# One x1 buffer, a context tile every six pairs of heads, and o's second half at other pairs, in a pre-norm decoder layer

## The chip, the cores and the metric

The program runs on one core of a Trainium2 chip. The metric is the device time of one execution in microseconds (us). The core has five engines that run their own instruction streams and meet at semaphores: TensorE (PE in the profile; its weight loads are PEld), VectorE (DVE), ScalarE (ACT), GpSimd (POOL) and SyncE (SP), which here issues all DMAs. VectorE, ScalarE and TensorE reach the accumulator memory PSUM; all but SP compute on the on-chip memory SBUF. Each engine works strictly in its own program's order, so an instruction that waits holds up all behind it.

## What is computed

One decoder layer on x of 4 batches x 1024 tokens x 1024 features, in float32, cut from the reference:

```python
x = x + attention(layernorm(x))          # causal, 16 query heads, 2 key/value heads of 64
x = x + xattn(layernorm(x), ctx, mask)   # fp8 quantised x @ fp8 quantised ctx, per batch, plus mask
x = x + ffn(layernorm(x))                # 16 experts choose 256 tokens each, one shared weight matrix
```

In the second line both x and ctx are scaled by 448 over the largest magnitude of the whole tensor, rounded to fp8 and scaled back. So the largest magnitude of layernorm(x), over all tokens, must be known before the first product, and the kernel takes per token the mean, the variance, the maximum and the minimum of x1, the result of the first line, while that is made.

## The kernel before, in words

The 4096 tokens are 32 **tiles** of 128 (t = 0 to 31). Eight tiles make a batch (t = 0 to 7 is batch 1, and so on; the code counts b from 0), and tile i = t % 8 of a batch attends to i + 1 blocks of 128 keys. Tiles with i = 0 to 3 are **narrow**, those with i = 4 to 7 **wide**. The 16 heads of a tile are worked as 8 **pairs** p = 0 to 7 (256 pairs in all, numbered t * 8 + p). A unit g is one pair in a narrow tile and one head in a wide tile. Float32 accuracy is had from products of float16 high and low halves, three for each product.

For a unit TensorE waits until its probabilities are there, makes the scores of unit g + 2 (L764 to L767), transposes unit g's probabilities (L795 narrow, L799 wide) in two parts c = 0 and 1, each of which waits until VectorE is through with the same part of unit g - 1, does its share of projection work (`fill`, L848), and last the product with the values of unit g - 1 (L807 to L809). ScalarE takes exponentials of unit g + 1 (L1074), then copies the transposed probabilities scaled, as the high half pT (`prob_high`, L1088 wide and L1083 narrow), and evacuates o (`evacuate_o`, L1096). VectorE finds the maximum of unit g + 2's scores (`row_max`, L1441 and L1444, ebias, in narrow tiles, L1448 in wide ones) and then makes the low half of pT (`prob_low`, L1464, L1458).

**Projection work** on TensorE is handed out in steps by `tile_groups` (L371): for each group of 8 steps it names the pairs it is spread over. There are q, k and v of tokens to come, and the output projection of the tile before, in two halves ("o", 0) and ("o", 1) (L832 to L834). A group's end is followed by its evacuation: ScalarE and VectorE split q or k into halves (L1045 to L1057, L1398, L1408), VectorE adds an o group onto x1 (`residual`, L1485). Wide tiles of the last batch have only the two o groups, over pairs 1 to 3 and 4 to 6.

**o** of a tile is split into halves c = 0 (pairs 0 to 3) and c = 1 (pairs 4 to 7): `o_high` on ScalarE (L1107), `o_low` on VectorE (L1476), then two DMA transposes on SP (`transpose_o`, L506) into oT, which the projection reads. o_high of c = 0 stands at pair 5 in narrow and at pair 4 in wide tiles; that of c = 1 at pair 1 of the next tile in narrow tiles and at pair 0 in wide ones, in wide tiles between evacuate_o and the second prob_high of the pair.

**x1** has two buffers of 4 KB a partition, for even and odd tiles. `load_x1` fetches x of tile t in tile t, for the residual in tile t + 1; `store_x1(t - 1)` follows late in tile t. Its statistics (halves, thirds, mean, keep, extremes) come in tile t + 2: at pair 1 two bn_stats, at pairs 2, 3, 4 one third each (a maximum and a minimum over 342 columns), at pair 3 the mean, at pair 4 its copy and the extremes, which count x1_max. Those of tiles 30 and 31 come after the loop.

**A context tile** (128 rows of ctx, 32 of them) is quantised beside the attention of batches 2 to 4: SP loads it, ScalarE scales it (`scale_ctx`), VectorE makes a rounding constant (`ctx_magic`, L1531), POOL does three instructions (L1861, L1863, L1869), SP stores it and loads the next. `contexts` (L446) gives each tile of t = 8 to 31 one, and two to the wide tiles of batches 2 and 3. The steps stand at pairs 1, 2 and the end of the tile, those of a second one at pairs 5, 6 and the end. POOL's program also has, in each tile of batches 1 to 3, first an inverse root (L1849 to L1852) that waits for a VectorE step of pair 2, for the layernorm of x in the batch to come. VectorE's work at the end of a pair stands in `extras` (L1544), ScalarE's too (L1136).

SP's loop (L566 on) goes once a tile through transpose_o of c = 1, the loads for magnitudes in batch 1, x1's load, the transposes of x, transpose_o of c = 0, x1's store, then the store and load of the context tile.

After the loop the last values, the output projection and the statistics of tile 31 are followed by the scales of the second part; that part (from about 1700 us on) isn't changed.

## Time and profile before

| what | value |
|---|---|
| median of 3 runs | 2236.82 us (2234.87 to 2237.62) |
| profiled execution | 2237.15 us, of which the span, first to last instruction, is 2235.4 us |
| mean granted clock of TensorE | 0.977 of full speed |
| busy | TensorE 93%, VectorE 81%, ScalarE 59%, POOL 19% |

"Busy" is the share of the span in which an engine has an instruction under way. TensorE's matmuls overlap, so its share is not that of its peak; where it matters, the starts of successive matmuls are read. A wait is put down to what ended it. The rows read for the prediction stand in the section after next.

### The profile page before, as it was taken

What the parts mean: (1) busy time and instruction counts of PE and PEld (TensorE: products, weight loads), DVE (VectorE), ACT (ScalarE), POOL (GpSimd) and SP (SyncE); (2) the same over time, 40 slices, a digit from 0 to 9 for tenths busy, and PEclk for the clock granted to TensorE, in tenths of its full rate; (3) what the DMA queues carried; (4) which work ended last, traced back from release to release, by engine and by line L of the source; (5) the groups of instructions that cost most, each with busy time, mean ns of one, the idle gap of its engine ahead of it and who ended that gap; (6) DMA issues with size and microseconds to landing.
All of it is one profiled execution on the core that took longest, in us unless ns stands there. A gap on an engine that the chain in (4) does not pass through costs nothing.

```text
span 2235.4 us, 45986 instructions
## 1 busy us (share of the span) xinstructions
PE 2074.4 (93%) x18402; PEld 1279.1 (57%) x18402; DVE 1817.4 (81%) x3572; ACT 1322.1 (59%) x2866; POOL 423.2 (19%) x313
## 2 busy tenths in 40 slices
PE   4978999998999999889999988999995999999997
PEld 3545566665565666646566664666772455555543
DVE  7657988987788888778888876779997999994569
ACT  5455667766576777666777756578883444442111
POOL 0000000001213432231143232212210000002059
PEclk9989999999999999999999999999998999999999
DMA  7024443323332232224222221225215456530087
GB/s 284 1 80 109 105 105 89 92 78 77 82 104 63 77 83 71 77 63 118 67 77 77 77 62 48 56 69 161 64 52 170 146 181 200 153 110 38 1 293 271
DMA packets 212807, 230.68 MB, mean 103 GB/s; under 512 B 162032, under 2 KB 162160, under 8 KB 212592
## 3 DMA queue, kind: packets, MB, share of 16 engines
q1 hardware_dynamic: 212592, 227.73, 34.7%
q8 instruction: 145, 2.38, 0.4%
q14 instruction: 70, 0.57, 0.1%
HBM read 130.17 MB, written 59.77 MB: 85 GB/s over the span
## 4 chain that ended last, share of the span: by engine, by line
PE 43%; DVE 30%; ACT 10%; issue 8%; DMA 2%; POOL 0%; SPq 0%; DVEq 0%; ACTq 0%
DVE pT L1464 5%; PE ps L799 5%; DVE unread L1448 3%; PE ps L735 3%; PE ps L737 3%; PE ps L736 3%; PE ps L964 3%; ACT prob L1074 2%; PE ps L965 2%; PE ps L966 2%; PE ps L764 2%; PE ps L767 2%; PE ps L928 2%; PE ps L832 2%; PE ps L834 2%
## 5 line engine op out<-in xcount | busy, mean ns | idle before, releaser
L1074 ACT ACTIVATE prob<-ps,ebias,sc 128x512 f32<-128x512 f32 (+7 forms) x512 | 424.3, 833 | 123.1 <-DVE unread L1448 95.1
L1464 DVE SCALAR_TENSOR_TENSOR pT<-ps,pT 128x384 f16<-128x384 f32 (+2 forms) x640 | 351.7, 591 | 75.2 <-ACT pT L1088 74.0
L1088 ACT ACTIVATE pT<-ps 128x384 f16<-128x384 f32 (+2 forms) x640 | 300.3, 524 | 80.3 <-PE ps L799 77.7
L1448 DVE TENSOR_SCALAR_CACHE_REDUCE unread<-ps,sc 128x640 fp8e4<-128x640 f32 (+3 forms) x256 | 275.4, 1076 | 57.0 <-PE ps L767 55.3
L764 PE MATMUL ps<-k_sb,q_sb 128*128 128x512 f16 (+3 forms) x768 | 250.5, 328 | 20.8 <-DVE k_sb L1398 11.1
L799 PE MATMUL ps<-id_f,prob 128*128 128x128 f32 x1664 | 233.5, 277 | 21.9 <-DVE pT L1464 20.5
L807 PE MATMUL ps<-v_sb,pT 128*128 128x64 f16 x2304 | 242.2, 193 | 5.6 <-ACT o_sb L1096 4.4
L767 PE MATMUL ps<-k_sb,q_sb 128*128 128x512 f16 (+3 forms) x768 | 247.0, 328 | 0.0
L809 PE MATMUL ps<-v_sb,pT 128*128 128x64 f16 x2304 | 242.3, 193 | 0.0
L808 PE MATMUL ps<-v_sb,pT 128*128 128x64 f16 x2304 | 242.3, 193 | 0.0
L807 PEld LDWEIGHTS ps<-v_sb,pT 128*128 128x128 f16 x2304 | 209.5, 98 | 50.5 <-ACT o_sb L1096 8.3
L1096 ACT ACTIVATE o_sb<-ps,rinv 128x64 f32<-128x64 f32 x512 | 132.5, 312 | 167.3 <-PE ps L809 147.5
L808 PEld LDWEIGHTS ps<-v_sb,pT 128*128 128x128 f16 x2304 | 205.5, 98 | 41.0
L735 PE MATMUL ps<-xT,wT 128*128 128x512 f16 x576 | 222.5, 386 | 4.8 <-DVE wT L1336 3.8
L736 PE MATMUL ps<-xT,wT 128*128 128x512 f16 x576 | 222.2, 386 | 0.0
L737 PE MATMUL ps<-xT,wT 128*128 128x512 f16 x576 | 221.4, 384 | 0.0
L799 PEld LDWEIGHTS ps<-id_f,prob 128*128 128x128 f32 x1664 | 185.7, 141 | 49.4 <-DVE pT L1464 36.3
L809 PEld LDWEIGHTS ps<-v_sb,pT 128*128 128x128 f16 x2304 | 205.8, 98 | 0.0
L832 PE MATMUL ps<-woT,oT 128*128 128x512 f16 x512 | 196.4, 384 | 3.9 <-DMA oT<-o_hl 2.5
L834 PE MATMUL ps<-woT,oT 128*128 128x512 f16 x512 | 195.9, 383 | 0.0
L833 PE MATMUL ps<-woT,oT 128*128 128x512 f16 x512 | 195.8, 383 | 0.0
L966 PE MATMUL ps<-w_e,x3T 128*128 128x512 f16 x512 | 194.2, 379 | 0.0
(237 smaller groups left out, 4328.4 us busy)
## 6 DMA issues: line engine op xcount, KB each, us to landing
cx<-in_ctx_dram SPq DMA_DIRECT2D x64, 512.0 KB, 4.1
x<-in_x_dram SPq DMA_DIRECT2D x32, 512.0 KB, 3.6
x_dram<-x SPq DMA_DIRECT2D x32, 512.0 KB, 3.1
x1l<-x_dram SPq DMA_DIRECT2D x32, 512.0 KB, 3.2
x_dram<-x1l SPq DMA_DIRECT2D x29, 512.0 KB, 2.6
x2l<-x_dram SPq DMA_DIRECT2D x28, 512.0 KB, 5.2
out_dram<-x2l SPq DMA_DIRECT2D x28, 512.0 KB, 3.8
xa<-in_x_dram SPq DMA_DIRECT2D x24, 512.0 KB, 4.4
```

What stands on the lines that cost most here:

```text
L735: mm(bank, wT[:, 0, d, cols], xT[:, 0, d, toks], start=(d == 0), stop=False)
L736: mm(bank, wT[:, 0, d, cols], xT[:, 1, d, toks], start=False, stop=False)
L764: mm(bank, q, k_sb[:, j, 0, c:c + n], start=True, stop=False)
L767: last = mm(bank, q, k_sb[:, j, 1, c:c + n], start=False, stop=True)
L799: last = nc.tensor.transpose(psT[:, blocks.start + n, :], prob[:, g % 2, k * P:(k + 1) * P], id_f[:])
L807: mm(o, own(0, t), v_sb[:, t, 0, vc], start=(t == 0), stop=False)
L808: mm(o, own(0, t), v_sb[:, t, 1, vc], start=False, stop=False)
L809: last = mm(o, own(1, t), v_sb[:, t, 0, vc], start=False, stop=(t == i))
L1074: A(prob[:, slot, 512 * j:512 * j + width], src, ACT.Exp, scale=col(CEXP), bias=ebias[:, slot, j:j + 1], accum_out=rsum[:, h:h + 1]).then_ ...
L1088: A(pT[:, slot, 0, keys, :], psT[:, blocks, :], ACT.Copy, scale=P_SCALE).then_inc(pT_hi, 1)
L1448: V.tensor_scalar(unread[:, 0:(i + 1) * P], flat(src)[:, 0:(i + 1) * P], col(NEXP), LIMIT, ALU.mult, ALU.min, accum_out=ebias[:, slot, 0:1 ...
L1464: V.scalar_tensor_tensor(out=pT[:, slot, 1, keys, :], in0=psT[:, blocks, :], scalar=P_SCALE, in1=pT[:, slot, 0, keys, :], op0=ALU.mult, op ...
```

## The change

There is one x1 buffer. x1 of tile t - 1 is loaded at pair 1 of tile t, once the extremes of tile t - 2 are taken and that tile is stored; its statistics follow in the same tile: halves and the first third at pair 6, the second third and the mean at pair 7, and the last third, the copy and the extremes at pair 0 of tile t + 1. A context tile begins every six pairs, from pair 64 on, with its scaling one, its magic step two and its store five pairs later. o_high and o_low of the second half stand at pair 1 of the next tile and those of the first at pair 5, in wide tiles behind the pair's second prob_high. The output projection goes to pairs 2 to 5 in the last batch's wide tiles; in tiles with i = 7 the first q group takes two pairs and the first o group one. SP's loop goes by pairs. TensorE waits for pT's low half ahead of each values product. The core of the diff:

```diff
-        x1 = at("x1", [P, 2, D], F32, R1 + 52 * KB)
+        x1 = at("x1", [P, D], F32, R1 + 56 * KB)
...
-                return [("o", 0, (1, 2, 3)), ("o", 1, (4, 5, 6))]
+                return [("o", 0, (2, 3)), ("o", 1, (4, 5))]
...
-                plan = [("q", q, (0,)), ("o", 0, (1, 2)), ("o", 1, (3,)), ("q", q + 1, (4, 5)), ("k", 0, (6,)), ("v", 0, (7,))]
+                plan = [("q", q, (0, 1)), ("o", 0, (2,)), ("o", 1, (3,)), ("q", q + 1, (4, 5)), ("k", 0, (6,)), ("v", 0, (7,))]
...
-        doubles = tuple(b * QT + i for b in (1, 2) for i in range(NARROW, QT))
-        contexts = {}
-        for t in range(QT, NT):
-            n = sum(map(len, contexts.values()))
-            contexts[t] = [n, n + 1] if t in doubles else [n]
+        context_at = {QT * PAIRS + 6 * n: n for n in range(NT)}
+        def context_of(pair, after):
+            return context_at.get(pair - after)
...
             def load_x1(t):
-                if t >= 2:
-                    sp.wait_ge(x1_stored[t % 2], t // 2 * 16)
-                    sp.wait_ge(x1_max, t - 1)
-                sp.dma_start(x1[:, t % 2, :], x_rows[t * P:(t + 1) * P, :]).then_inc(x1_loaded[t % 2], 16)
+                if t:
+                    sp.wait_ge(x1_max, t)
+                    sp.wait_ge(x1_stored[(t - 1) % 2], ((t - 1) // 2 + 1) * 16)
+                sp.dma_start(x1[:], x_rows[t * P:(t + 1) * P, :]).then_inc(x1_loaded[t % 2], 16)
...
+                for p in range(PAIRS):
+                    pair = t * PAIRS + p
+                    if b == B - 1 and i == NARROW and p == 0:
+                        sp.wait_ge(qk_done, len(qk_n))
+                        sp.wait_ge(v_done, len(v_n))
+                        sp.dma_start(w_st[:], expert_w[0:4 * P, :].rearrange("(t p) n -> p t n", p=P)).then_inc(we_loaded[0], 16)
+                    if b == B - 1 and i == NARROW and p == 3:
+                        load_batch(0)
+                        load_x1l(2, 2)
+                        load_x1l(3, 3)
+                    if b == B - 1 and NARROW < i < QT - 1 and p == 0:
+                        load_we(2 * (i - NARROW) + 2)
+                        load_we(2 * (i - NARROW) + 3)
+                    if p == 1 and t:
+                        if t > 1:
+                            load_x1(t - 1)
+                        transpose_o(t - 1, 1)
+                    if context_of(pair, 5) is not None:
+                        n = context_of(pair, 5)
+                        store_cq(n)
+                        if n + 1 < NT:
+                            load_ctx(n + 1)
+                    if p == 5:
+                        if b < B - 1:
+                            transpose_x(t)
+                            if t + 1 < (B - 1) * QT:
+                                load_xa(t + 1)
+                    if p == (5 if i < NARROW else 6):
+                        transpose_o(t, 0)
+                    if p == (6 if i < NARROW else 7) and t:
+                        store_x1(t - 1)
...
+                pair = pair_of(g)
+                pe.wait_ge(pT_lo, 2 * g + 2)
...
                         evacuate_o(pair - 1)
-                        if p == 0 and i:
+                        prob_high(g + 1)
+                        if batch_end(g):
+                            exponentials(g + 2)
+                        if p == 1:
                             o_high(t - 1, 1)
-                        if p == 4:
+                        if p == 5:
                             o_high(t, 0)
-                        prob_high(g + 1)
...
-                    if i < NARROW and t and p == 1 or i >= NARROW and p == 0:
+                    if t and p == 1:
                         o_low(t - 1, 1)
...
+                    if t and p == 6:
+                        x1_halves(t - 1)
+                        third(0)
+                    if t and p == 7:
+                        third(1)
+                        x1_mean(t - 1)
+                    if t >= 2 and p == 0:
+                        third(2)
+                        x1_keep(t - 2)
+                        extremes(t - 2)
...
             row_sums(NT * PAIRS - 1)
-            x1_halves(NT - 2, 0)
-            for k in range(3):
-                third(0, k)
-            x1_mean(NT - 2, 0)
-            x1_keep(NT - 2, 0)
+            third(2)
+            x1_keep(NT - 2)
             extremes(NT - 2)
             o_low(NT - 1, 1)
```

## Rows read from the trace of the kernel before

**Rows 1.** The page: busy us, share of the span and instructions of each engine.

```profile
PE 2074.4 (93%) x18402; PEld 1279.1 (57%) x18402; DVE 1817.4 (81%) x3572; ACT 1322.1 (59%) x2866; POOL 423.2 (19%) x313
```

**Rows 2.** Waits, 127.9 to 1686.2 us: who waited for whom, total us, times, longest.

```profile
PEld ps L799 <- DVE pT L1464: 36.3, 88, 1.9
...
PEld ps L795 <- DVE pT L1458: 28.7, 25, 4.1
...
PEld ps L795 <- DVE pT L1464: 18.3, 33, 3.9
```

**Rows 3.** Windows, tile 10, pairs 5 and 7: length, then busy us by engine.

```profile
640.80:646.60 5.80, 4.96 (x45) 2.83 (x43) 5.69 (x11) 4.75 (x12) 3.79 (x2) 1.00 0.12 36
...
651.80:656.60 4.80, 4.80 (x44) 2.93 (x43) 2.57 (x7) 3.35 (x8) 0.00 (x0) 1.00 1.04 249
```

**Rows 4.** Windows, tiles 28 to 31 as one stretch.

```profile
1500.30:1686.20 185.90, 177.15 (x2189) 127.91 (x2187) 172.86 (x364) 155.77 (x342) 36.29 (x12) 1.00 0.29 90
```

**Rows 5.** Windows, tile 29, pairs 0, 1 and 7.

```profile
1544.02:1548.50 4.48, 4.18 (x58) 3.04 (x56) 3.68 (x10) 4.34 (x12) 0.00 (x0) 1.00 0.27 103
1548.50:1554.36 5.86, 5.86 (x67) 4.12 (x68) 5.86 (x13) 5.36 (x12) 0.00 (x0) 1.00 0.37 60
...
1583.05:1587.46 4.41, 4.26 (x59) 3.22 (x58) 4.37 (x11) 3.86 (x9) 0.00 (x0) 1.00 0.77 137
```

**Rows 6.** Timeline of TensorE, tile 24: two projection steps begin (start, us, instruction).

```profile
1354.49 0.38 PE L832 MATMUL ps<-woT,oT 128*128 128x512 f16 x1
...
1355.13 0.38 PE L832 MATMUL ps<-woT,oT 128*128 128x512 f16 x1
```

**Rows 7.** Timelines of VectorE and ScalarE behind the last pair of heads.

```profile
1685.29 1.27 DVE L1491 BATCH_NORM_STATS2 bst<-x 128x6 f32<-128x512 f32 x2
...
1689.40 0.68 DVE L1476 SCALAR_TENSOR_TENSOR o_hl<-o_sb,o_hl 128x512 f16<-128x512 f32 x1
...
1686.82 0.63 ACT L1107 ACTIVATE o_hl<-o_sb 128x512 f16<-128x512 f32 x1
```

**Rows 8.** Groups by line, VectorE, 127 to 1690 us: busy us, mean ns.

```profile
L1505 DVE TENSOR_REDUCE ext<-x 128x1 f32<-128x342 f32 x93 | 46.6, 501 | 0.2
```

**Rows 9.** The chain of waits, whole span: three of its longest pieces (start, us).

```profile
680.46 2.28 DVE ebias L1444
...
1326.00 2.74 DVE k_sb L1398
1354.19 2.58 DVE q_sb L1408
```

**Rows 10.** Timelines of POOL and VectorE in tile 24; L1408's and L1444's durations (ns).

```profile
1353.87 2.35 POOL L1863 TENSOR_TENSOR cx<-cx 128x1024 f32<-128x1024 f32 x1
1356.30 2.68 POOL L1869 TENSOR_TENSOR cq<-cx 128x1024 bf16<-128x1024 f32 x1
...
1354.19 5.34 DVE L1408 TENSOR_TENSOR q_sb<-qt,q_sb 64x512 f16<-64x512 f32 x2
...
L1408 DVE TENSOR_TENSOR q_sb<-qt,q_sb x112: 684/686/2752, 141.0 to 1504.7; 64x512 f16<-64x512 f32 x112
...
L1444 DVE TENSOR_SCALAR ebias<-negmax,sc x126: 228/229/2314, 128.8 to 1488.7; 128x2 f32<-128x2 f32 x126
```

**Rows 11.** Timelines of VectorE and POOL in tile 8.

```profile
552.85 1.39 DVE L1408 TENSOR_TENSOR q_sb<-qt,q_sb 64x512 f16<-64x512 f32 x2
...
548.85 0.59 POOL L1849 TENSOR_SCALAR root<-root 128x1 f32<-128x1 f32 x1 [12.57 <-DVE root L1380]
...
551.96 3.67 POOL L1861 TENSOR_SCALAR cx<-cx 128x1024 f32<-128x1024 f32 x1
```

**Rows 12.** The page: DMA issues, KB each, us from issue to landing.

```profile
cx<-in_ctx_dram SPq DMA_DIRECT2D x64, 512.0 KB, 4.1
x<-in_x_dram SPq DMA_DIRECT2D x32, 512.0 KB, 3.6
```

**Rows 13.** Semaphore waits of TensorE's sequencer at one line: duration ns min/median/max.

```profile
L858 PEldq EVENT_SEMAPHORE  x60: 51/51/51, 291.2 to 1490.2; - x60
```

More of the change, by code:

```diff
@@ L558, in _ @@
                 load_mag(n)
-            def load_mags(t, pairs):
-                for p in pairs:
+            for t in range(NT):
+                b, i = divmod(t, QT)
+                for p in range(PAIRS):
[29 more added lines that the diff above has]
+                        store_x1(t - 1)
@@ L817, in values @@
                     pe.wait_ge(v_lo, v_n[b, 1 if i else 0] + 1)
-                pair = t * PAIRS + (u if i < NARROW else u // 2)
-                if (i < NARROW or u % 2 == 0) and pair:
+                pair = pair_of(g)
+                pe.wait_ge(pT_lo, 2 * g + 2)
+                if pair and (i < NARROW or u % 2 == 0):
                     pe.wait_ge(o_ready, pair)
@@ L1138, in extras @@
                         x_high(t)
-                    for k, n in enumerate(contexts.get(t, [])):
-                        if p == 1 + 4 * k:
-                            scale_ctx(n)
+                    if context_of(t * PAIRS + p, 1) is not None:
+                        scale_ctx(context_of(t * PAIRS + p, 1))
                     if b == B - 1 and i >= NARROW and p in we_at(i):
@@ L1483, in residual, with x1_halves, x1_mean, x1_keep @@
                 dve.wait_ge(wo_done, 2 * w + half + 1)
-                own = x1[:, w % 2, half * 512:half * 512 + 512]
+                own = x1[:, half * 512:half * 512 + 512]
                 V.scalar_tensor_tensor(out=own, in0=ps[:, bank, :], scalar=col(U_O), in1=own,
                                        op0=ALU.mult, op1=ALU.add).then_inc(x1_ready, 1)
-            def x1_halves(w, par):
+            def x1_halves(w):
                 dve.wait_ge(x1_ready, 2 * w + 2)
                 for half in range(2):
-                    last = V.bn_stats(bst2[:, half, :], x1[:, par, half * 512:half * 512 + 512])
+                    last = V.bn_stats(bst2[:, half, :], x1[:, half * 512:half * 512 + 512])
                 last.then_inc(x1_bn, 1)
-            def x1_mean(w, par):
+            def x1_mean(w):
                 dve.wait_ge(x1_bn, 2 * w + 1)
-                V.bn_aggr(mv2t[:, par, :], bst2[:]).then_inc(x1_bn, 1)
-            def x1_keep(w, par):
+                V.bn_aggr(mv2t[:, w % 2, :], bst2[:]).then_inc(x1_bn, 1)
+            def x1_keep(w):
                 dve.wait_ge(x1_bn, 2 * w + 2)
-                V.tensor_copy(mv2[:, ds(w, 1), :].rearrange("p a s -> p (a s)"), mv2t[:, par, :]).then_inc(x1_mv, 1)
-            def third(par, k):
-                own = x1[:, par, ds(k * (D // 3), D // 3 + 1)]
+                V.tensor_copy(mv2[:, ds(w, 1), :].rearrange("p a s -> p (a s)"), mv2t[:, w % 2, :]).then_inc(x1_mv, 1)
+            def third(k):
+                own = x1[:, ds(k * (D // 3), D // 3 + 1)]
                 V.tensor_reduce(ext[:, 0, ds(k, 1)], own, AX_X, ALU.max)
@@ L1512, in extremes @@
                 V.tensor_reduce(mn2[:, ds(w, 1)], ext[:, 1, :], AX_X, ALU.min).then_inc(x1_max, 1)
-            def whole_x1(w, par):
-                x1_halves(w, par)
-                for k in range(2):
-                    third(par, k)
-                x1_mean(w, par)
-                third(par, 2)
-                x1_keep(w, par)
-                extremes(w)
             def tile_max(n):
@@ L1566, in extras @@
                         o_low(t, 0)
-                    for k, n in enumerate(contexts.get(t, [])):
-                        if p == 2 + 4 * k:
-                            ctx_magic(n)
+                    if context_of(pair, 2) is not None:
+                        ctx_magic(context_of(pair, 2))
                     if (t, p) in mag_n:
@@ L1650, in _ @@
             residual(NT - 1, 1, S_BANK)
-            whole_x1(NT - 1, 1)
+            x1_halves(NT - 1)
+            for k in range(2):
+                third(k)
+            x1_mean(NT - 1)
+            third(2)
+            x1_keep(NT - 1)
+            extremes(NT - 1)
             dve.wait_ge(sd2_ready, 1)
@@ L1876, in _ @@
                     G.partition_all_reduce(am3r[:], am3[:], P, bass.bass_isa.ReduceOp.max).then_inc(amcr_ready, 1)
-                for n in contexts.get(t, []):
-                    context(n)
+                for p in range(PAIRS):
+                    if context_of(t * PAIRS + p, 2) is not None:
+                        context(context_of(t * PAIRS + p, 2))
             pool.wait_ge(am3_ready, 1)
```

57 lines of the change are left out of this document (6 added, 51 removed).

## The prediction

> **What bounds the kernel now.** I read the page's busy line first: TensorE is busy 2074.4 of 2235.4 us and VectorE 1817.4 [rows 1]. Neither share says what ends last, so I went to the waits of the attention stretch, 127.9 to 1686.2 us, which holds everything that the change touches but the last few microseconds. There TensorE waits almost only for one thing: before the transpositions of prob (L795 in the narrow tiles, L799 in the wide ones) it waits until VectorE has written the low half of pT. That is 28.7 + 18.3 = 47.0 us in the narrow tiles and 36.3 us in the wide ones [rows 2]. The change cannot give more than these 83 us, as TensorE's own instructions stay the same.
>
> VectorE is late where its extra work between two prob_low steps is long. In tile 10 (narrow) VectorE is busy 5.69 of the 5.80 us of pair 5 and 2.57 of the 4.80 us of pair 7 [rows 3]: work stands in the middle of the tile, and room is left at its end. In the last four tiles (28 to 31) there is no such room: VectorE is busy 172.86 of 185.9 us [rows 4], 93%.
>
> So I use one rule for a pair of heads: it lasts as long as the longer of TensorE's work and VectorE's work in it. Tile 29 bears it out by pair [rows 5]. Pair 7 has 59 matmuls, none of the output projection, lasts 4.41 us, and VectorE is busy 4.37 of it; pair 0 with 58 lasts 4.48. Pair 1 has 9 projection matmuls more and lasts 5.86. One projection step is three matmuls and 1355.13 - 1354.49 = 0.64 us [rows 6], so pair 1 holds 1.9 us of projection and 3.9 us of the rest.
>
> **Part 1, the statistics of x1.** What a tile needs (two halves, three thirds, mean, copy, extremes) takes 1689.40 - 1685.29 = 4.1 us of VectorE [rows 7]; a third alone is two reductions of 0.50 us [rows 8]. Its instructions stay; they move from pairs 1 to 4, two tiles late, to pairs 6 and 7 (halves and a third, 2.1 us; a third and the mean, 1.0) and pair 0 of the next tile (a third, copy, extremes, 1.2).
>
> Narrow tiles: pairs 6 and 7 have the room (2.2 us in pair 7 of tile 10), pairs 3 to 5 lose about 2 us in front of the waits. I take 15 of the 47.0 us as gone. A third, not all: the chain of waits has its longest pieces in these pairs not in statistics but in single VectorE instructions held up for over 2 us (ebias, 2.28 at tile 11, the q split, 2.58 at tile 24) [rows 9], and these stay (part 2). Bounds: 5 (these alone set the stalls) to 25.
>
> Wide tiles of batches 1 to 3: pairs 2 and 3 get shorter extras, pairs 6, 7 and 0 longer ones, and all of these pairs have projection steps on TensorE. I take 0, with bounds -8 and +6, against 36.3 us of waits in all sixteen wide tiles.
>
> Last batch, wide tiles: here it costs. The output projection is moved as well, from pairs 1 to 6 (3, 3, 2 steps and again) to pairs 2 to 5 (4 each). So four pairs (0, 1, 6, 7) have no projection instead of two, and into just these go the 4.1 us of statistics and o_low (0.68 [rows 7]). VectorE needs there 4 x 3.9 to 4 x 4.4 us (pair 1 less its projection; pair 7) + 4.8 = 20.4 to 22.4 us, and it is the longer one. The four projection pairs become TensorE's: 4 x (3.9 + 4 x 0.64) = 25.8 us. Sum 46.2 to 48.2 against 43.4 now (1587.46 - 1544.02 [rows 5]): +2.8 to +4.8 a tile. VectorE can run late by something like a microsecond across the one switch in a tile, so I stay in the lower half: **4 x 3.5 = +14 us**, bounds +8 and +19.
>
> **Part 2, the context tiles.** Thirty-two stay thirty-two, and their instructions too; one begins every six pairs. Before, the eight wide tiles of batches 2 and 3 take two each and the twelve narrow tiles of batches 2 to 4 one each; now the narrow tiles, 96 of the 192 pairs, take 96 / 6 = 16 instead of 12. That matters for a lock: in tile 24 POOL's two tensor_tensor run 2.35 and 2.68 us back to back, and VectorE's two q split instructions take 5.34 us together where the median is 0.69 each [rows 10]. Narrow pairs have a small ebias instruction every 4 to 5 us (median 0.23, worst 2.31 us [rows 10]), wide pairs none. A context tile thus meets one or two such waits in a narrow tile, each on average half of a 2.35 us instruction, 1.2 us: 4 more tiles x 1.5 = **+6 us**. Bounds: 0 (they fall where VectorE has room) and +12.
>
> Against this stands a rule of the Trainium skill, SBUF — State Buffer, section Who interferes with whom: a VectorE instruction with two SBUF inputs contends with a GpSimd instruction that reads SBUF, and whichever issues second blocks until the first is done. By that rule the q split would be held up under POOL's first context instruction as well, a lockout of 8.4 us instead of the 4.7 of the last two. The trace agrees for the tensor_tensor and not for the first one: in tile 8 both q splits end in 1.39 us inside L1861, which had begun 0.9 us before [rows 11].
>
> The order of waits is the other half. In a context tile that begins at pair 6 the magic step comes at pair 0 of the next tile, but POOL's program has that tile's inverse root first, which waits for VectorE's pair 2. From its start to L1861's it is 551.96 - 548.85 = 3.1 us [rows 11], then 3.67 + 2.35 + 2.35 = 8.4 us of context [rows 10, 11], then store and load of the next context tile (4.1 us [rows 12]): 15.6 us after pair 2, where ScalarE scales the next one at pair 5. Three narrow pairs of tile 9 or 18 are 14 to 17 us. ScalarE waits up to 3 us there, twice; SP is held at that store, and behind it are the next context load, transposes of x and o, none due within the tile. Wide pairs (6 us and more) cover it. **+3 us**, bounds 0 and +6.
>
> In tile 23 no context runs at pair 7 any more: its k split was held 2.74 us by that on the chain [rows 9]: -2.5. All three batch ends get a third and a mean (1.0 us) behind pair 7, half of it on the path: +1.5. Together **-1 us**.
>
> **Part 3, the rest.** x1's load waits for the extremes at pair 0 and has until pair 2 or 3; that is at least two pairs for 3.6 us [rows 12], and on SP only the o transposes of pair 1, due two pairs later, stand behind it. o_high behind prob_high instead of before it is ScalarE's own reordering; TensorE's gain or loss I bound by 0.6 us (one o_high [rows 7]) a half tile and take as nothing, as VectorE sets the pace in those pairs. The wait before values is always met when it is reached, since the transpositions before it waited for more. At worst it is one semaphore instruction of 0.051 us [rows 13] in 256 pairs, 13 us if none were hidden; 60 of the same kind stand in the trace, issued while earlier matmuls still run. I take 0.
>
> The tail: o_low of tile 31 starts at 1689.40 though ScalarE's half was ready at 1687.45, as tile 30's statistics stand before it [rows 7]. Only a third of these is left there: -1.9; the x1 load now just ahead of the last transposes takes some of it: **-1 us**, bounds -1.9 and +2.
>
> **Sum**: -15 + 6 + 3 + 0 + 14 - 1 - 1 = +6 us on the profiled execution's 2237.15 (span 2235.4 and 1.75 around it); that run is 0.3 above the median of the three. Forecast **2243 us**.
>
> **Rivals.** (a) *Balance wins*: statistics are most of what makes the narrow tiles wait; 25 of 47.0 us go, the wide tiles gain 6, the last batch costs only 8. 2237 - 25 - 6 + 8 + 6 - 2 = 2218 at the end of it, 2228 half-way. For it: pair 5 against pair 7 of tile 10. Against: the held instructions in the chain. Chance 0.22, time 2228. (b) *Cancelled*: the last batch costs its lower bound and the narrow relief is as taken: 2237 - 15 + 9 + 8 - 2 = 2237, within 4.5. Chance 0.26. (c) *SP and POOL in line*: the context chain of tiles 9, 18 and the like stalls ScalarE in full, locks at their upper bound, and a k split meets the lock (tile 25, pair 0): 2243 + 6 + 3 + 2 = 2254. It decides from the point where three narrow pairs are shorter than 15.6 us. Chance 0.12. (d) *Held under POOL's first instruction too*: L1861 (3.67 us [rows 11]) would hold q splits of narrow tiles as well, five of them by half of it: 2243 + 9 = 2252. Chance 0.02, as the two in tile 8 ended inside it. (This is what the rule of the Trainium skill above would make of the change.)
>
> **How the numbers follow.** The forecast itself has 0.38 and its own range 2241.5 to 2250. A difference of 0.2%, 4.5 us, is about what a measurement here can tell from none. Slower: 0.38 + 0.12 + 0.02 = 0.52; within: 0.26; faster: 0.22. The range, 2228 to 2258, goes to the middle of (a) and past (c), and leaves out some 0.2 at both ends.
>
> **What would show it.** Right: tiles 28 to 31 last about 200 us instead of 185.9, their pairs 0, 1, 6, 7 with VectorE over 95% busy; narrow tiles' waits on pT fall by a third; o_low of tile 31 begins as soon as o_high ends; a wait of ScalarE's cx scaling on a load in tiles 9 and 18. Wrong: last four tiles under 190 us, or L795's waits cut by half.

## The result, and the profile after

The changed kernel takes 2249.3 us (median of 7 runs, 2243.03 to 2253.07) against 2236.38 us (7 runs, 2234.3 to 2237.75): ratio **1.0058, 95% interval 1.0043 to 1.0072**, slower by 13 us. The forecast was 2243 us, slower, with a range of 2228 to 2258. The profiled execution of the changed kernel took 2245.12 us (span 2243.3), so it is one of the shorter ones; what is read from it explains 8 of the 13 us, and where the medians of the experiments say more I give them beside it. The lines of the code moved: L801 and L797 are the transpositions that were L799 and L795, L1465 and L1459 write pT's low half, L1477 is o_low (L1476 before), L1390 x_low (L1389), L1409 the q split, L1445 ebias, L1853, L1855 and L1861 GpSimd's three context instructions.

First the page's busy line and the waits of the attention stretch, 127 to 1700 us (us in total, times, longest), of the changed kernel:

```profile
PE 2072.5 (92%) x18372; PEld 1283.2 (57%) x18402; DVE 1825.6 (81%) x3572; ACT 1318.4 (59%) x2866; POOL 424.4 (19%) x313
...
PEld ps L801 <- DVE pT L1465: 49.0, 90, 3.3
PEld ps L797 <- DVE pT L1459: 22.4, 25, 3.2
ACT cx L1119 <- DMA cx<-in_ctx_dram: 12.3, 4, 5.4
PEld ps L797 <- DVE pT L1465: 10.9, 21, 2.5
```

Against [rows 1, 2]: the narrow tiles' waits fell from 47.0 to 22.4 + 10.9 = 33.3 us, the wide tiles' rose from 36.3 to 49.0, and ScalarE has a wait that was not there, 12.3 us for the load of a context tile.

The windows view gives the lengths. The last lines here sum four stretches each, the narrow tiles of the four batches (first transposition of tile 0, 8, 16, 24 to that of tile 4, 12, 20, 28); first the kernel before:

```profile
sum 653.07, PE 609.50 PEld 366.00 DVE 506.21 ACT 414.16 POOL 129.24; mean PE 152.38 PEld 91.50 DVE 126.55 ACT 103.54 POOL 32.31
```

The changed kernel, the same sum, then the one stretch of tiles 28 to 31, and four pairs in it (tile 28 pairs 6 and 7, tile 29 pair 0, tile 30 pair 7; the third number from the end is the granted clock):

```profile
sum 638.99, PE 600.96 PEld 365.74 DVE 510.80 ACT 417.36 POOL 162.34; mean PE 150.24 PEld 91.44 DVE 127.70 ACT 104.34 POOL 40.59
...
1489.49:1694.33 204.84, 182.85 (x2189) 131.14 (x2187) 176.26 (x364) 156.85 (x343) 47.32 (x17) 0.98 0.30 94
...
1523.94:1529.08 5.14, 3.67 (x54) 2.77 (x51) 4.91 (x10) 3.44 (x9) 3.70 (x2) 1.00 0.25 51
1529.08:1537.65 8.57, 5.33 (x53) 3.93 (x51) 7.90 (x19) 5.13 (x13) 0.00 (x0) 0.76 0.63 217
1537.65:1542.65 5.00, 5.00 (x57) 4.21 (x56) 3.84 (x9) 3.72 (x9) 0.00 (x0) 0.73 0.32 107
1631.05:1639.58 8.53, 6.45 (x68) 4.65 (x66) 8.27 (x19) 5.04 (x12) 7.67 (x3) 0.80 0.00 0
```

So the narrow tiles gained 14.1 us, tiles 28 to 31 lost 18.9 (185.9 [rows 4] to 204.8), and the wide tiles of batches 1 to 3, from 719.3 to 722.0 us by the same view, lost 2.7. The rest, outside of attention, is 0.4. Together +7.9 us, the difference of the two spans.

One piece of what the new places cost is seen in one line. The view by line of VectorE's o_low gives min/median/max of its 64 instructions in ns, before and after:

```profile
L1476 DVE SCALAR_TENSOR_TENSOR o_hl<-o_sb,o_hl x64: 673/682/689, 154.5 to 1689.4; 128x512 f16<-128x512 f32 x64
```

```profile
L1477 DVE SCALAR_TENSOR_TENSOR o_hl<-o_sb,o_hl x64: 670/682/2843, 153.6 to 1695.7; 128x512 f16<-128x512 f32 x64
```

Before, not one o_low was longer than 689 ns; now some take up to 2843. The timelines of VectorE and GpSimd of the changed kernel in tile 16, pairs 5 and 6, show why:

```profile
958.76 2.44 DVE L1390 SCALAR_TENSOR_TENSOR xhl<-xa,xhl 128x1024 f16<-128x1024 f32 x1
961.12 2.83 DVE L1477 SCALAR_TENSOR_TENSOR o_hl<-o_sb,o_hl 128x512 f16<-128x512 f32 x1
...
957.77 2.35 POOL L1855 TENSOR_TENSOR cx<-cx 128x1024 f32<-128x1024 f32 x1
960.20 3.21 POOL L1861 TENSOR_TENSOR cq<-cx 128x1024 bf16<-128x1024 f32 x1
```

x_low and o_low, both at pair 5, stand under GpSimd's last two context instructions. o_low ends 0.54 us after GpSimd's instruction (963.95 against 963.41): it was held until then and ran after it. TensorE's weight loads then stand idle for 3.2 us at pair 6 of tile 16, until pT's low half is written. Holds of o_low in tiles 10, 13 and 19 make 1.5, 2.4 and 1.7 us in the same way. The prediction had priced ebias and the q split as the ones that are held, not these two.

### The profile page after: what moved, and what is told of

It is laid out like the page before. It is cut to its first block, busy times and chain, and to the rows that moved or that the text cites. A ratio compares the mean times of both kernels' runs of the same rounds, so it can differ in the third digit from the quotient of the medians.

```text
span 2243.3 us, 46206 instructions
## 1 busy us (share of the span) xinstructions
PE 2072.5 (92%) x18372; PEld 1283.2 (57%) x18402; DVE 1825.6 (81%) x3572; ACT 1318.4 (59%) x2866; POOL 424.4 (19%) x313
## 4 chain that ended last, share of the span: by engine, by line
PE 51%; DVE 25%; ACT 7%; issue 6%; DMA 3%; POOL 1%; SPq 1%; DVEq 0%; ACTq 0%; POOLq 0%
PE ps L801 5%; PE ps L835 4%; PE ps L837 4%; PE ps L836 4%; DVE pT L1465 4%; PE ps L766 3%; PE ps L769 3%; DVE unread L1449 3%; PE ps L739 3%; PE ps L737 3%; PE ps L738 3%; PE ps L966 3%; PE ps L967 2%; PE ps L968 2%; PE ps L930 2%
## 5 line engine op out<-in xcount | busy, mean ns | idle before, releaser
L1465 DVE SCALAR_TENSOR_TENSOR pT<-ps,pT 128x384 f16<-128x384 f32 (+2 forms) x640 | 351.6, 591 | 67.0 <-ACT pT L1090 65.2
L801 PE MATMUL ps<-id_f,prob 128*128 128x128 f32 x1664 | 235.4, 278 | 35.5 <-DVE pT L1465 34.2
L809 PEld LDWEIGHTS ps<-v_sb,pT 128*128 128x128 f16 x2304 | 210.1, 98 | 54.0 <-issue 14.1
L801 PEld LDWEIGHTS ps<-id_f,prob 128*128 128x128 f32 x1664 | 186.9, 141 | 63.7 <-DVE pT L1465 49.0
L835 PE MATMUL ps<-woT,oT 128*128 128x512 f16 x512 | 194.2, 379 | 4.6 <-ACT qt L1047 1.8
L836 PE MATMUL ps<-woT,oT 128*128 128x512 f16 x512 | 194.0, 379 | 0.0
L837 PE MATMUL ps<-woT,oT 128*128 128x512 f16 x512 | 194.0, 379 | 0.0
```

The lines of the kernel that those rows point to most:

```text
L801: last = nc.tensor.transpose(psT[:, blocks.start + n, :], prob[:, g % 2, k * P:(k + 1) * P], id_f[:])
L809: mm(o, own(0, t), v_sb[:, t, 0, vc], start=(t == 0), stop=False)
L1465: V.scalar_tensor_tensor(out=pT[:, slot, 1, keys, :], in0=psT[:, blocks, :], scalar=P_SCALE, in1=pT[:, slot, 0, keys, :], op0=ALU.mult, op ...
```

## The experiments

Two theories went into them. Mine, from the prediction: the last four tiles lose because statistics and bare pairs meet, the new schedule of context tiles costs some 7 us, and one x1 buffer gains in narrow tiles. Against it, that VectorE's sum of work decides and places do not matter, or that one part costs alone. All runs were timed in 5 rounds against the kernel before; ratios are to that kernel.

**Output projection back (e1).** The changed kernel with:

```diff
-                return [("o", 0, (2, 3)), ("o", 1, (4, 5))]
+                return [("o", 0, (1, 2, 3)), ("o", 1, (4, 5, 6))]
```

> The changed kernel with o's output projection in the last batch's wide tiles back at pairs 1 to 3 and 4 to 6. Theory (statistics of x1 and bare pairs meet): the last four tiles fall from 204.8 us to about 190, and the kernel from 2249 to about 2235 us. Rival 1 (VectorE is at 93% there, so it is the sum of its work that counts, wherever it stands): within 3 us of 2249. Rival 2 (the grouping costs by itself): 2230 or less.

Measured 2242.25 us, ratio 1.0033 (1.0021 to 1.0045). Half of what I expected. Last four tiles:

```profile
1498.29:1697.46 199.17, 181.26 (x2189) 130.96 (x2187) 177.21 (x365) 155.10 (x343) 47.48 (x17) 0.98 0.31 94
```

**Only the output projection moved (e2)**, the opposite edit on the kernel before.

> The kernel before, with only the output projection of the last batch's wide tiles at pairs 2 to 5. Theory: the four bare pairs hold only o_low and the halves (1.9 us of VectorE instead of 4.8), 0 to 2 us a tile, so 2236 + 4 = 2240 us. Rival 2 (the grouping costs by itself, through TensorE's and ScalarE's chain in pairs without projection): 2236 + 15 = 2251. Rival 1 (only VectorE's sum counts): 2236.

Measured 2242.84 us, ratio 1.0028 (1.0020 to 1.0037). The grouping costs by itself, about 6 us; in its profile 4.5 us in the last four tiles:

```profile
1501.12:1691.53 190.41, 179.18 (x2189) 127.67 (x2187) 173.19 (x364) 155.86 (x342) 36.27 (x12) 1.00 0.30 93
```

**Statistics over few columns (e3).**

```diff
+                wide = 16 if 27 <= w <= 30 else 512
-                    last = V.bn_stats(bst2[:, half, :], x1[:, half * 512:half * 512 + 512])
+                    last = V.bn_stats(bst2[:, half, :], x1[:, half * 512:half * 512 + wide])
...
-                own = x1[:, ds(k * (D // 3), D // 3 + 1)]
+                own = x1[:, ds(k * (D // 3), 8 if 27 <= w <= 30 else D // 3 + 1)]
```

> The changed kernel, where the statistics of x1 of tiles 27 to 30 are taken over 32 and 24 of the 1024 columns only, so that their values are not those of the tile; instructions, order and waits are as they were. About 3.3 us of VectorE go from the bare pairs of each of the last four tiles. Theory: 2249 - 13 = 2236 us, last four tiles about 191 us. Rival 2 (bare pairs are limited by something other than VectorE): 2247 or more. Rival 3 (the granted clock, 0.73 to 0.80 in pair 7 of tiles 28 and 30, carries most of the excess and falls for another reason): 2244, with the clock still low there.

Measured 2237.1 us, ratio 1.0009 (1.0000 to 1.0018): 12 us less than the changed kernel, as expected. VectorE's work in the last four tiles fell from 176.26 to 166.14 us and their length from 204.84 to 194.96, nearly one for one. That rules out that pairs without projection are limited by something other than VectorE. The third rival, a low clock that falls for another reason, isn't borne out in tile 30: in its pair 7 the granted clock is 1.00, 0.80 in the changed kernel, and the pair takes 5.57 us in place of 8.53. In pair 7 of tile 28 it rises less, from 0.76 to 0.85.

```profile
1492.55:1687.51 194.96, 180.04 (x2189) 129.22 (x2187) 166.14 (x365) 156.58 (x343) 47.37 (x17) 0.99 0.32 99
```

**Context tiles back (e4).**

```diff
-        context_at = {QT * PAIRS + 6 * n: n for n in range(NT)}
+        doubles = tuple(b * QT + i for b in (1, 2) for i in range(NARROW, QT))
+        context_at = {1: {}, 2: {}, 5: {}}
+        for t in range(QT, NT):
+            for k in range(2 if t in doubles else 1):
+                n = len(context_at[1])
+                context_at[1][t * PAIRS + 1 + 4 * k] = n
+                context_at[2][t * PAIRS + 2 + 4 * k] = n
+                context_at[5][t * PAIRS + (3 if t in doubles and not k else 7)] = n
```

> The changed kernel with the context tiles back at the pairs of the kernel before (one per tile from tile 8 on, two in the wide tiles of batches 2 and 3; a first one of two is stored at pair 3). Theory (the new schedule costs 6 us of locks, 3 us of ScalarE's stalls, less 2.5 at tile 23): 2249 - 7 = 2242 us. Rival (where context tiles stand makes no difference, VectorE has room): within 2 us of 2249. Rival (they collide with the bare pairs of the last four tiles, five context tiles instead of four): 2249 - 15 = 2234, with the gain in the last four tiles.

Measured 2228.22 us, ratio **0.9974 (0.9964 to 0.9984)**: the new schedule costs 21 us by the medians, 19 by the ratios, 17 by the profiled spans (2243.3 against 2226.4). I had expected 7, the rival with the bare pairs 15. ScalarE's wait for the load is 0.2 us in place of 12.3, and o_low is held no more. By the windows view the narrow tiles are 6.8 us shorter than in the changed kernel, the last four 5.8, the other wide ones 2.6; the remaining 1.7 lie outside of attention. This kernel's rows (sum over narrow tiles; tiles 28 to 31; o_low):

```profile
sum 632.18, PE 596.23 PEld 364.70 DVE 501.10 ACT 413.06 POOL 131.64; mean PE 149.06 PEld 91.18 DVE 125.27 ACT 103.27 POOL 32.91
...
1480.31:1679.32 199.01, 180.24 (x2189) 128.69 (x2187) 172.85 (x363) 155.31 (x342) 36.30 (x12) 0.99 0.29 89
...
L1488 DVE SCALAR_TENSOR_TENSOR o_hl<-o_sb,o_hl x64: 672/681/693, 153.9 to 1680.7; 128x512 f16<-128x512 f32 x64
```

**Both back (e5)**, the edits of e1 and e4 together.

> The changed kernel with both the context tiles and the output projection of the last batch's wide tiles as before; what is left of the change is the one x1 buffer with its statistics, o's second half at other pairs, and TensorE's wait. Theory (the parts add up: contexts back gave 21 us, groups back 7): 2249 - 28 = 2221 us, last four tiles about 190 us, 16 us faster than the kernel before. Rival (with the context tiles out of the way, VectorE's sum limits the last four tiles, and the groups give nothing): 2228.

Measured 2225.17 us, ratio **0.9962 (0.9950 to 0.9973)**. Against e1 it is the edit of e4 a second time: 17 us by the medians, 16 by the ratios. It also beats both kernels: what remains of the change, one x1 buffer with its statistics in the same tile and o's second half elsewhere, is a gain of 9 us. The last four tiles are still 8.5 us longer than before, not the 4 that I expected:

```profile
sum 632.98, PE 596.69 PEld 364.55 DVE 501.36 ACT 413.15 POOL 131.52; mean PE 149.17 PEld 91.14 DVE 125.34 ACT 103.29 POOL 32.88
...
1481.07:1675.56 194.49, 179.04 (x2189) 129.83 (x2187) 173.46 (x363) 154.62 (x342) 36.29 (x12) 0.98 0.29 88
```

With e2, e4 and e5 the last four tiles stand in a square, all with context tiles as before:

| tiles 28 to 31, us | projection at 1 to 6 | projection at 2 to 5 |
|---|---|---|
| statistics two tiles late | 186.0 (before) | 190.4 (e2) |
| statistics at pairs 6, 7, 0 | 194.5 (e5) | 199.0 (e4) |

The two edits cost 4.5 and 8.5 us alone and 13.0 together: they add up. They don't need to meet, as I had thought.

**Without the added wait (e6).**

```diff
-                pe.wait_ge(pT_lo, 2 * g + 2)
...
+            pe.wait_ge(pT_lo, 2 * LAST + 2)
             values(LAST)
```

> The changed kernel without TensorE's wait for pT's low half ahead of each product with the values; the one wait after the loop is back. Theory (the wait is always met when TensorE reaches it): no difference, 2249 within 4 us. Rival (one semaphore instruction of 0.051 us in front of 256 pairs is not hidden): 2249 - 13 = 2236.

Measured 2247.2 us, ratio 1.0053 (1.0040 to 1.0065), against 1.0058 with the wait: no difference that these intervals show.

**GpSimd's work cut short (e7).**

```diff
-                G.tensor_scalar(m, m, RND, RND_MIN, ALU.mult, ALU.max).then_inc(most, 1)
+                G.tensor_scalar(m[:, 0:128], m[:, 0:128], RND, RND_MIN, ALU.mult, ALU.max).then_inc(most, 1)
...
+                w = 128 if n else D
-                G.tensor_tensor(cq[:], cx[:, 0, :], cx[:, 1, :], ALU.subtract).then_inc(cq_ready, 1)
+                G.tensor_tensor(cq[:, 0:w], cx[:, 0, 0:w], cx[:, 1, 0:w], ALU.subtract).then_inc(cq_ready, 1)
```

> The changed kernel, where GpSimd's three instructions of a context tile work on 128 of its 1024 columns (the first tile's last one on all); the other columns aren't quantised. Order and waits are as they were. Neither can VectorE be held for long nor does the chain from one context tile to the next get late. Theory (held VectorE instructions and ScalarE's waits for the load are what the new schedule costs, and the same holds cost about 10 us in the old schedule too): 2249 - 21 - 10 = 2218 us. Rival (the load waits alone, 12.3 us of ScalarE in four places, 8 of it on the path): 2241. Rival (neither; the order of VectorE's and ScalarE's own steps costs): 2247 or more.

Measured 2217.32 us, ratio 0.9920 (0.9907 to 0.9933), as the theory had it: 32 us less. Still, tiles 28 to 31 take 202.5 us in its windows, so what GpSimd holds is not what makes these four longer. The edit also cuts ScalarE's waits for the load, from 12.3 to 3.6 us, so by itself it doesn't tell the holds from these waits.

**One input on GpSimd (e8).**

```diff
-                G.tensor_tensor(v, v, m, ALU.add).then_inc(total, 1)
+                G.tensor_scalar(v, v, 1.0, 0.0, ALU.mult, ALU.add).then_inc(total, 1)
...
-                G.tensor_tensor(cq[:], cx[:, 0, :], cx[:, 1, :], ALU.subtract).then_inc(cq_ready, 1)
+                G.tensor_scalar(cq[:], cx[:, 0, :], 1.0, 0.0, ALU.mult, ALU.add).then_inc(cq_ready, 1)
```

> The changed kernel, where the last two GpSimd instructions of a context tile are tensor_scalar instructions with one input over the same 1024 columns, so that the values aren't rounded. I estimate each at about the 3.6 us of the first, tensor_scalar too, so a context tile takes 11 us of GpSimd instead of 8.4. Theory (what holds VectorE is GpSimd's instruction with two inputs): no VectorE instruction is held by over 1 us any more, ScalarE's waits for the load get up to 2.5 us longer in four to six places: 2249 - 25 + 10 = 2234 us. Rival (any long GpSimd instruction holds VectorE): 2249 or more, with held instructions left in the trace.

Measured 2218.63 us, ratio 0.9921 (0.9909 to 0.9933). The time says little about the theory, since these instructions took 1.06 and 1.15 us and not 3.6, so the chain got shorter, not longer. The trace says more. GpSimd's groups by line (busy us, mean ns), and in tile 16 VectorE's o_low beside GpSimd's L1861:

```profile
L1853 POOL TENSOR_SCALAR cx<-cx 128x1024 f32<-128x1024 f32 x32 | 118.6, 3706 | 431.8 <-DVE cx L1522 430.9
L1861 POOL TENSOR_SCALAR cq<-cx 128x1024 bf16<-128x1024 f32 x32 | 36.8, 1151 | 2.6
L1855 POOL TENSOR_SCALAR cx<-cx 128x1024 f32<-128x1024 f32 x32 | 34.0, 1063 | 2.7
...
952.86 1.52 DVE L1477 SCALAR_TENSOR_TENSOR o_hl<-o_sb,o_hl 128x512 f16<-128x512 f32 x1
...
951.87 1.98 POOL L1861 TENSOR_SCALAR cq<-cx 128x1024 bf16<-128x1024 f32 x1
```

o_low takes 1.52 us in place of 0.68 and ends 0.53 us after GpSimd's instruction, just as under the tensor_tensor. So an instruction with one input holds it too, only for its shorter time. Holding two inputs against one was the wrong distinction.

**Context tiles one pair later (e9).**

```diff
-        context_at = {QT * PAIRS + 6 * n: n for n in range(NT)}
+        context_at = {QT * PAIRS + 6 * n + (1 if n < 28 else 0): n for n in range(NT)}
```

> The changed kernel with context tiles 0 to 27 one pair later; still one every six pairs and as many in narrow tiles. Theory (which VectorE instruction stands under GpSimd's last two context instructions decides: in tiles 10, 13, 16 and 19 that is o_low at pair 5, held 2.16 us each time, with 8.7 us of stalls of TensorE at pair 6 of these tiles, and the shift takes it out from under them; other pieces change places): 2249 - 9 = 2240 us, those four stalls gone. Rival (the number of context tiles in narrow tiles decides, as my prediction counted): 2249 within 4.

Measured 2247.73 us, ratio 1.0059 (1.0047 to 1.0071): no gain. The four stalls at pair 6 are gone, as expected (no weight load waits over 0.6 us in any of them), but others came, of the same size: in tile 13, pair 0, the two q splits take 5.38 us together, where they were 1.4 before, and TensorE's weight loads stall for 4.1.

```profile
742.29 5.38 DVE L1409 TENSOR_TENSOR q_sb<-qt,q_sb 64x512 f16<-64x512 f32 x2
...
742.03 2.35 POOL L1855 TENSOR_TENSOR cx<-cx 128x1024 f32<-128x1024 f32 x1
744.45 2.67 POOL L1861 TENSOR_TENSOR cq<-cx 128x1024 bf16<-128x1024 f32 x1
```

**Inverse root behind the context tile (e10).** In GpSimd's program a context tile whose magic step is at pair 0 goes first:

```diff
+                if context_of(t * PAIRS, 2) is not None:
+                    context(context_of(t * PAIRS, 2))
                 if t < (B - 1) * QT:
                     inverse_root(t)
...
-                for p in range(PAIRS):
+                for p in range(1, PAIRS):
```

> The changed kernel, where GpSimd's program has a context tile whose magic step is at pair 0 ahead of that tile's inverse root instead of behind it (tiles 9, 12, 15, 18, 21). Theory (the root delays the chain to the next context tile, and ScalarE waits 12.3 us in four places for its load): the waits in tiles 9, 10, 18 and 19 fall below 3 us together; on the path they are the 4.4 us of tile 18 pair 6 and 1.0 of tile 10 pair 3: 2249 - 5 = 2244 us. Rival (these waits are beside the path): 2249 within 2. Rival (the root now comes late and the layernorm of x waits): 2249 + 5.

Measured 2247.06 us, ratio 1.0062 (1.0045 to 1.0078): no gain that shows. The waits did fall, from 12.3 to 4.6 us,

```profile
ACT cx L1119 <- DMA cx<-in_ctx_dram: 4.6, 2, 2.6
```

and tile 18 is 3.2 us shorter, but holds grew in other places, so this run doesn't price the load waits alone.

How much VectorE is held can be added up from its timelines: for each instruction in attention that took over 0.15 us more than the median of its line and shape, what it took above that.

| kernel | held, us | median, us |
|---|---|---|
| before | 40.6 | 2236 |
| changed | 47.8 | 2249.3 |
| e9, one pair later | 46.3 | 2247.7 |
| e10, root behind | 55.6 | 2247.1 |
| e4, e5, context tiles back | 35.4, 35.7 | 2228.2, 2225.2 |
| e8, one input | 11.2 | 2218.6 |
| e7, 128 columns | 2.4 | 2217.3 |

**Two attempts at the last four tiles (e11, e12).** Both start from e4. In e11:

```diff
-                return [("o", 0, (2, 3)), ("o", 1, (4, 5))]
+                return [("o", 0, (0, 1, 2)), ("o", 1, (3, 4, 5, 6))]
...
-            return (4, 6) if i == NARROW else (2, 5)
+            return (4, 5) if i == NARROW else (2, 5)
```

> One x1 buffer and o's second half as changed, context tiles as before, and in the last batch's wide tiles the output projection spread over pairs 0 to 6 (first half 0 to 2, second 3 to 6) with tile 28's second w_e step at pair 5 instead of 6. Theory (a pair lasts as long as the longer of TensorE's and VectorE's work, so the projection belongs where the statistics stand, and the pile of w_e, halves and a third at tile 28's pair 6 makes its stall of 5 us): the last four tiles fall from 194.5 us with the projection at pairs 1 to 6 to 188, the kernel from 2225 to 2219 us. Rival (VectorE's sum limits these tiles): 2225.

Measured 2263.61 us, ratio 1.0129 (1.0116 to 1.0142), last four tiles 228.3 us. TensorE reaches the projection before o's second half is transposed:

```profile
PEld ps L846 <- DMA oT<-o_hl: 26.2, 7, 6.3
```

The first group, too, needs all of o, its second half from its fifth step on (pair 1 here); I had taken it to need the first half only. e12 has the grouping of e1 and e11's w_e step, and spreads the statistics:

```diff
+                    late = (NT - 4, NT - 3, NT - 2)
                     if t and p == 6:
                         x1_halves(t - 1)
-                        third(0)
+                        if t not in late:
+                            third(0)
                     if t and p == 7:
-                        third(1)
-                        x1_mean(t - 1)
-                    if t >= 2 and p == 0:
+                        if t in late:
+                            third(0)
+                        else:
+                            third(1)
+                            x1_mean(t - 1)
+                    if t - 1 in late and p == 0:
+                        third(1)
+                        x1_mean(t - 2)
+                    if t >= 2 and p == (1 if t - 1 in late else 0):
                         third(2)
```

> As in the run with context tiles and output projection back (2225 us), but in tiles 28 to 30 the statistics are spread over four pairs instead of three: halves at pair 6, a third at pair 7, a third and the mean at pair 0, a third and the extremes at pair 1 of the next tile, and tile 28's second w_e step stands at pair 5 instead of 6. Theory (what the statistics cost here is the pile at pair 6, up to 3.3 us of VectorE ahead of the next unit, whose stalls at pair 7 are 4.9, 2.7 and 3.9 us): the last four tiles fall from 194.5 to about 189 us, the kernel to 2219. Rival (VectorE's sum in pairs with little projection decides, wherever in them it stands): 2225 within 3.

Measured 2231.04 us, ratio 0.9994 (0.9984 to 1.0003); e5 remains the best. The stalls at pair 7 did fall: the longest wait of a weight load there goes from 3.4, 2.2 and 2.2 us in e5 to 1.7, 1.4 and 1.4, so the pile was most of their cause. But the extremes now end at pair 1, x1's load waits for them, and o's transposes stand behind that load on SP:

```profile
1536.59 0.33 SPq L545 DMA_DIRECT2D x<-in_x_dram  x1
1537.01 2.50 SPq L525 DMA_TRANSPOSE oT<-o_hl  x2
...
PEld ps L846 <- DMA oT<-o_hl: 10.1, 6, 3.0
...
1535.81:1546.10 10.29, 7.52 (x69) 4.79 (x68) 6.51 (x17) 5.93 (x13) 4.81 (x2) 0.83 0.36 77
```

TensorE's wait for them is 10.1 us (4.9 in e5), worst in pair 2 of tile 29, the last line, which takes 10.3 us at a granted clock of 0.83.

## Why the prediction was right, and where it was wrong

The direction and the range hold, and the forecast of +6 us met +13 (+8 in the profiled execution). Of its terms, one was wrong and another too small, and they offset each other: by the profiles the narrow tiles gave 5 to 6 us more than forecast and the context tiles cost 9 more. That the sum came as near as it did is luck.

**Narrow tiles, -15.** With context tiles as before it is 653.1 - 632.2 = 20.9 us (e4) and 20.1 (e5): right in kind, within 5 to 25, and too small by 5 to 6. The step behind it, that the longest pieces of the chain are held instructions "and these stay", was not right throughout: with the old schedule and the new statistics VectorE is held for 35.4 us in place of 40.6, in the narrow tiles for 25.2 in place of 34.3. The row that the term started from, VectorE busy 5.69 of the 5.80 us of tile 10's pair 5 [rows 3], was misread for the same reason. Two of its instructions, the layernorm's xa and the copy of the mean, stood under GpSimd's last two (medians 0.81 and 0.16 us); in the timeline of the kernel before:

```profile
639.90 2.54 DVE L1385 TENSOR_SCALAR xa<-xa,mv,root 128x1024 f32<-128x1024 f32 x1
...
643.20 1.49 DVE L1500 COPY mv<-mv2t 128x2 f32<-128x2 f32 x1
```

About 3 of the 5.69 us thus went to two held instructions, whose usual lengths sum to 1.0.

**Wide tiles of batches 1 to 3, 0.** 719.3 before, 719.4 in e4. Held.

**Last batch, +14.** 13.0 us in e4: the size is right. The reason is only half right. The rule, a pair lasts as long as the longer of TensorE's and VectorE's work, is borne out by e3, and the projection pairs come out at 26.7 us a tile (25.8 predicted). But the four others take 23.1, not 20.4 to 22.4, and my base of 43.4 us was that of one tile, where the mean of the four is 46.5. VectorE is busy 93% of the time of pairs 0, 1, 6 and 7 in the changed kernel, not over 95%, and 92% in the kernel before, so that sign told nothing. The cost also doesn't come from the meeting of both edits, as the square shows; the expectation of e1 was wrong for that.

**Context tiles, +6 + 3 - 1 = +8. This is the step that failed**: 17 us by the profiled spans, 21 by the medians and 19 by the ratios, at and above the upper end of its bounds (12 + 6 - 1). The prediction's sentence was that "a context tile thus meets one or two such waits in a narrow tile", from ebias and the q split, with "wide pairs none". Three things stand in its place. First, o_low and x_low are held as well; before, no context instruction happened to stand beside them (o_low's maximum was 0.689 us), so the trace of before showed no price, and I took that for no exposure. It did show others that the prediction left out: xa (L1385) was held for 11.3 us in all, more than the 7.1 of the q splits, and the copy of the mean (L1500) for 3.3. Second, wide tiles pay too: tile 13 has one of these stalls, and the total held in wide tiles is 13.3 us, 6.2 before; 10.2 of it stands in e4 too, so the new schedule adds 3.1. Third, the last four tiles have five context tiles beside them instead of four, and tile 30's magic step falls on pair 6, on top of halves and a third; that part is 5.8 us (204.8 against 199.0 in e4), 3.4 of them in tile 30. e7, with hardly a hold left, still has 3.5 of the 5.8, so it is mostly no hold. That the magic step's place makes it is argued from these rows; no run moved that step alone.

The load waits were forecast at two places of up to 3 us. They came at tiles 9 and 18 (2.5 and 5.4 us), in the order of work described, and also at the context tiles after these, in tiles 10 and 19 (2.8 and 1.7). ScalarE and GpSimd in tile 18 of the changed kernel: the root's start, the store and load on SP, and the scaling:

```profile
1026.87 0.23 POOL L1841 TENSOR_SCALAR root<-root 128x1 f32<-128x1 f32 x1 [29.07 <-DVE root L1381]
...
1038.63 0.33 SPq L532 DMA_DIRECT2D wq_dram<-cq  x1
1039.00 0.43 SPq L528 DMA_DIRECT2D cx<-in_ctx_dram  x1
...
1042.98 1.15 ACT L1119 ACTIVATE cx<-cx,sc 128x1024 f32<-128x1024 f32 x1 [5.41 <-DMA cx<-in_ctx_dram]
```

From the root to the scaling it is 16.1 us (15.6 in the prediction). Behind the scaling in tile 18 stands ScalarE's evacuation of o, and TensorE's weight loads wait 3.05 and 0.65 us at that pair. Beside the three other load waits none waits over 0.3 us; the 1.1 us at pair 3 of tile 10 end with a transpose of o and come before ScalarE's wait. In e10, where tile 18's wait is gone, that tile is 3.2 us shorter. So the +3 was about the right size. Of the other 13 to 14 us of the profiled 17, 5.8 lie in the last four tiles; what is left is put down to the holds, which e7 and e8 show without pricing them alone.

**The lock under GpSimd's first context instruction, rival (d).** The prediction set a rule against tile 8, where q splits ran unhindered inside L1861 of the kernel before, 0.9 us after its start. For q splits that holds in the changed kernel too: six begin 1.1 to 3.5 us after the start of GpSimd's first instruction (now L1853) and take their usual 0.69 us. It doesn't hold for every instruction. In the changed kernel's timelines ebias of tile 16 begins 0.41 us after L1853 and ends 1.06 us after its start, though that lasts 3.63:

```profile
954.47 0.64 DVE L1445 TENSOR_SCALAR ebias<-negmax,sc 128x2 f32<-128x2 f32 x1
...
954.05 3.63 POOL L1853 TENSOR_SCALAR cx<-cx 128x1024 f32<-128x1024 f32 x1 [7.02 <-DVE cx L1522]
```

One more ebias and three copies of the mean that begin in its first 0.7 us end at 1.06 us as well. Five ebias that begin 2.7 us or later after its start end within 0.03 us of its end; the seven that begin in between take their usual 0.23. So the first instruction does hold VectorE, but only some instructions, and only near its start and its end. The price of the rival, 9 us of held q splits, is not borne out.

The Trainium skill, SBUF — State Buffer, section Who interferes with whom, also says that VectorE's reductions on this chip never contend with GpSimd, and that two SBUF inputs on VectorE's side and one read on GpSimd's are enough. The trace agrees: of eleven reductions of the thirds that began under GpSimd's last two context instructions not one was lengthened, nine o_low were, by 0.27 to 2.16 us, and e8 shows the hold with one input. Under the first context instruction it differs: the six q splits above have two SBUF inputs and were not held, and there the measurement decides. Whoever goes by that list finds o_low and x_low on it.

**The wait before values, 0.** e6: 2 us, within the intervals. **The tail, -1.** o_low of tile 31 starts right behind ScalarE's half, as forecast,

```profile
1695.02 0.63 ACT L1109 ACTIVATE o_hl<-o_sb 128x512 f16<-128x512 f32 x1
...
1695.68 0.69 DVE L1477 SCALAR_TENSOR_TENSOR o_hl<-o_sb,o_hl 128x512 f16<-128x512 f32 x1 [0.23 <-ACT o_hl L1109]
```

but from the end of attention to the end of the span it is 549.0 us against 549.2: most of it was given back. **Batch ends, -1.** Tile 23 is 1.8 us shorter, tile 7 0.7 shorter, tile 15 2.0 longer: -0.5.

Open: why the changed kernel's runs are spread over 10 us, where those of before lie within 3.5. The traces show where it lies. The edits of e1 and e3 leave the narrow tiles as they are in the changed kernel, yet these tiles sum to 649.6 and 641.7 us there, against 639.0; 5.8 us of e1's excess lie in tile 17 alone. With the old places of the context tiles the sums are 632.2, 633.0 and 632.6 (e4, e5, e12). So the 14.1 us that the narrow tiles gained in the profile are from the favourable end, and the gap between 17 and 21 us lies within this spread.

## What to carry to other kernels

Before work of GpSimd is moved beside VectorE, list each VectorE instruction that can stand under it by its operands (both in SBUF, or SBUF to SBUF), not by what was held in the trace at hand; a place that was never hit shows no price. Here a shift by one pair moved the holds and nearly kept their sum (e9, 46.3 against 47.8 us), while the old places held VectorE for 35.4, so count the holds for a place before choosing it. Shorter GpSimd instructions leave far less (e7, e8); both runs leave out work that the kernel needs, so they show the price and not yet a way to save it. And a change of several parts is worth taking apart: here one part gained 9 us, the others cost over 20, and the part alone beats both kernels.

## What the runs showed of the hardware that I had not expected

- GpSimd's tensor_scalar over 128 x 1024 takes 1.06 us in place of L1855 (e8: times 1, plus 0) and 3.7 as L1853 (times a constant, maximum with another), with the same shape and type. L1853 holds VectorE's ebias and the copy of the mean when they begin in its first 0.7 us, and ebias again from 2.7 us on, but no q split that begins 1.1 to 3.5 us after its start. Why only these stays open.
- The hold goes both ways: L1861 takes 3.21 or 3.22 us where x_low is under way at its start (tiles 13, 16, 19), 2.35 to 2.69 elsewhere.
- After a stall of TensorE of 3.06 us in tile 28, pair 7, the mean granted clock of that pair is 0.76 and of the next 0.73, though TensorE is busy for all 5.00 us of that one. In e12, where the longest stall of that pair is 1.44 us, it is 1.00 in both. In the kernel before the clock was 1.00 throughout these tiles [rows 4].
